# Relative values of an attention stage in blocks of eight queries; the row maximum turned and spread in two halves

## What was changed

Relative values are made for 8 queries at once: 64 stationary columns (8 queries x 8 heads) and 128 moving columns (8 table rows x 16), written to 64 partitions of a PSUM tile of two banks; VectorE picks the diagonal in eight operations instead of four, and the copy out of PSUM is twice as long. The PSUM bank comes from the tile in which the maximum is turned: it holds four 128-column blocks instead of eight, so the two halves of the maximum follow one another through it, and their steps are spread between the score steps.

```diff
-TVA, TVB = 132, 510
+TVA, TVB = 136, 510
-    ros = sb("ros", [P, 8, 4, DK])
+    ros = sb("ros", [P, 8, 8, DK])
-    tps = ps("tps", [P, 8, P])
-    ro = ps("ro", [P, 8, 4, DK])
+    tps = ps("tps", [P, 4, P])
+    ro = ps("ro", [P, 8, 8, DK])
...
             for q in range(8):
-                for c in range(4):
-                    l = 16 * q + 4 * c
-                    u0 = table_column(k * P - l - 3 - LOWEST)
-                    nc.tensor.matmul(ro[32 * c:32 * c + 32, q].rearrange("p j d -> p (j d)"),
-                                     prob[:, q // 4, l % 64 // 4].rearrange("p h l -> p (h l)"),
-                                     tvs[:, u0:u0 + 4, :].rearrange("p j d -> p (j d)"),
-                                     start=(m == 0 and q == 0), stop=False, skip_group_check=True)
+                for c in range(2):
+                    l = 16 * q + 8 * c
+                    u0 = table_column(k * P - l - 7 - LOWEST)
+                    nc.tensor.matmul(ro[64 * c:64 * c + 64, q].rearrange("p j d -> p (j d)"),
+                                     prob[:, q // 4, l % 64 // 4:l % 64 // 4 + 2].rearrange("p b h l -> p (b h l)"),
+                                     tvs[:, u0:u0 + 8, :].rearrange("p j d -> p (j d)"),
+                                     start=(m == 0 and q % 4 == 0), stop=False, skip_group_check=True)
...
-    def turn_max(pe, g):
-        pe.wait_ge(S["mxd"], START + (g + 1) * NI)
-        pe.wait_ge(S["mb"], START + g * 2)
-        pe.wait_ge(S["pvt"], START + g - 1)
+    def turn_max(pe, g, half):
+        if half == 0:
+            pe.wait_ge(S["mxd"], START + (g + 1) * NI)
+            pe.wait_ge(S["mb"], START + g * 2)
+            pe.wait_ge(S["pvt"], START + g - 1)
+        else:
+            pe.wait_ge(S["mcol"], START + g * 2 + 1)
...
+        for c in range(4 * half, 4 * half + 4):
+            last = nc.tensor.transpose(tps[:, c % 4, :], lanes[:, c * P:(c + 1) * P], cst[:, C_ID:C_ID + P])
+        last.then_inc(S["turned"], 1)
...
+    def spread_max(pe, g, half):
+        pe.wait_ge(S["mcol"], START + g * 2 + 2)
+        if half:
+            pe.wait_ge(S["mb"], START + g * 2 + 1)
+        for c in range(4 * half, 4 * half + 4):
+            last = nc.tensor.transpose(tps[:, c % 4, :], mcol[:, c:c + 1].to_broadcast([P, P]), cst[:, C_ID:C_ID + P])
+        last.then_inc(S["mbp"], 1)
...
-                    if ahead and j == NI - NX + 1:
-                        turn_max(pe, gg + 1)
-                    step(gg, i, j, ahead)
-                    step(gg, i, j + 1, ahead)
-                    if ahead and j == NI - NX + 1:
-                        spread_max(pe, gg + 1)
+                    for u in range(2):
+                        if ahead and j == NI - NX + 1:
+                            turn_max(pe, gg + 1, u)
+                        if ahead and j == NI - NX + 3:
+                            spread_max(pe, gg + 1, u)
+                        step(gg, i, j + u, ahead)
...
-                    if ahead and j == NI - NX + 4:
-                        max_out(gg + 1, 1 - g2)
+                    if ahead and 3 <= j - NI + NX <= 4:
+                        max_out(gg + 1, 1 - g2, j - NI + NX - 3)
...
-                for j in range(1, 4):
-                    dve.wait_ge(S["rsum"], START + gg * 4 + j)
+                for j in range(1, 8):
+                    dve.wait_ge(S["rsum"], START + gg * 8 + j)
                     nc.vector.scalar_tensor_tensor(rsum[:], ros[:, :, j, :], own[:, j:j + 1], rsum[:], ALU.mult, ALU.add).then_inc(S["rsum"], 1)
...
-                    if ahead and j == NI - NX + 1:
-                        query_max(gg + 1)
+                    if ahead and 1 <= j - NI + NX <= 2:
+                        query_max(gg + 1, j - NI + NX - 1)
...
-    consts[p, C_MASKV + 3 - p % 4] = 1
+    consts[p, C_MASKV + 7 - (p // 32 % 2 * 4 + p % 4)] = 1
```

More of the change, by code:

```diff
@@ L972, in table_column @@
     def table_column(u):
-        return u if u < P + 1 else u + (REL if u + 3 < TVB + 3 else 0) - TVB + TVA
+        return u if u < P + 1 else u + (REL if u < TVB else 0) - TVB + TVA
     def score_step(gg, j):
@@ L1041, in values @@
         last.then_inc(S["used"], 1)
-    def turn_max(pe, g):
-        pe.wait_ge(S["mxd"], START + (g + 1) * NI)
-        pe.wait_ge(S["mb"], START + g * 2)
-        pe.wait_ge(S["pvt"], START + g - 1)
-        lanes = mx[:].rearrange("p a b h l -> p (a b h l)")
[L1049 to L1060, removed]
+    def turn_max(pe, g, half):
[5 more added lines that the diff above has]
+            pe.wait_ge(S["mcol"], START + g * 2 + 1)
+        lanes = mx[:].rearrange("p a b h l -> p (a b h l)")
+        for c in range(4 * half, 4 * half + 4):
[8 more added lines that the diff above has]
+        last.then_inc(S["mbp"], 1)
     def turn_sums(pe, gg, more):
@@ L1174, in _ @@
                 scores(pe, 0, 0, 0, m)
-            turn_max(pe, 0)
-            spread_max(pe, 0)
+            for half in range(2):
+                turn_max(pe, 0, half)
+            for half in range(2):
+                spread_max(pe, 0, half)
             for m in range(NX):
@@ L1192, in exps, with max_out @@
                 nc.scalar.activation(slot(g2, USE[m]), slot(g2, USE[m]), ACT.Exp).then_inc(S["prob"], 1)
-            def max_out(g, g2):
-                if not isinstance(g, int) or g:
+            def max_out(g, g2, half):
+                if half == 0 and (not isinstance(g, int) or g):
                     act.wait_ge(S["sub"], START + (g - 1) * NI)
[L1197 to L1200, removed]
+                act.wait_ge(S["mbp"], START + g * 2 + half + 1)
+                nc.scalar.activation(mb[:, g2, half].rearrange("p b h l -> p (b h l)"),
+                                     tps[:].rearrange("p c l -> p (c l)"), ACT.Copy).then_inc(S["mb"], 1)
             def sums_out(gg):
                 act.wait_ge(S["used"], START + (gg + 1) * NI)
-                act.wait_ge(S["rsum"], START + gg * 4)
+                act.wait_ge(S["rsum"], START + gg * 8)
                 nc.scalar.activation(ros[:], ro[:], ACT.Copy).then_inc(S["rov"], 1)
@@ L1232, in _ @@
                 store_scores(0, 0, m, None)
-            max_out(0, 0)
+            for half in range(2):
+                max_out(0, 0, half)
             for m in range(NX):
@@ L1242, in store @@
             def store(gg):
-                pool.wait_ge(S["rsum"], START + gg * 4 + 4)
+                pool.wait_ge(S["rsum"], START + gg * 8 + 8)
                 for c in range(4):
@@ L1272, in subtract, with query_max @@
                 nc.vector.tensor_tensor(tile, tile, mb[:, g2], ALU.subtract).then_inc(S["sub"], 1)
[L1274 to L1277, removed]
+            def query_max(g, half):
+                dve.wait_ge(S["turned"], START + g * 2 + half + 1)
+                nc.vector.tensor_reduce(mcol[:, 4 * half:4 * half + 4], tps[:], AX_X, ALU.max).then_inc(S["mcol"], 1)
             def diagonal(g, g2):
@@ L1317, in _ @@
             diagonal(1, 1)
-            own = cst[:, C_MASKV:C_MASKV + 4]
+            own = cst[:, C_MASKV:C_MASKV + 8]
             dve.wait_ge(S["split"], START + 3)
@@ L1321, in _ @@
                 running_max(0, 0, m)
-            query_max(0)
+            for half in range(2):
+                query_max(0, half)
             for m in range(SUB_LEAD):
```

## The computation

```python
Q, K, V = ...                                   # [2, 16 heads, 2048, 16]
rel_pos = jnp.arange(L)[None, :] - jnp.arange(L)[:, None] + (MAX_LEN - 1)   # MAX_LEN = 256
rel_k = relative_k[rel_pos]                     # tables of 511 rows of 16
rel_v = relative_v[rel_pos]
scores = jnp.einsum('bhld,bhrd->bhlr', Q, K) * scale
scores = scores + jnp.einsum('bhld,lrd->bhlr', Q, rel_k)
attn = jax.nn.softmax(scores, axis=-1)
out = jnp.einsum('bhlr,bhrd->bhld', attn, V)
out = out + jnp.einsum('bhlr,lrd->bhld', attn, rel_v)
```

## The kernel as it stood

| | |
|---|---|
| time, median of 3 runs | 4145.8 us |
| profiled execution: its time / its span | 4162.49 us / 4160.8 us |
| mean granted TensorE clock, share of full speed | 0.902 |
| TensorE (PE) busy | 3065.3 us, 74%, 89,508 matmul records |
| weight load (PEld) busy | 2537.3 us, 61% |
| VectorE (DVE) busy | 3081.9 us, 74% |
| ScalarE (ACT) busy | 2272.8 us, 55% |
| GpSimd (POOL) busy | 815.9 us, 20% |
| relative-value products (L1030): records / busy | 30,720 / 578.1 us |
| value products (L1039): records / busy | 16,384 / 649.1 us |
| idle of PE before L1030, of it "issue" | 90.3 us, 76.8 us |

### Profiler output for the unedited kernel

How to read it: one execution, slowest core, us unless ns; L and a number is a source line. 1 busy time by engine, 2 the same in 40 slices (tenths; PEclk the granted TensorE clock), 3 DMA queues, 4 the chain that set the end, 5 groups by cost and what they waited for, 6 DMA issues and landing times. The chain is left out here.

```text
span 4160.8 us, 213517 instructions
## 1 busy us (share of the span) xinstructions
PE 3065.3 (74%) x89508; PEld 2537.3 (61%) x89508; DVE 3081.9 (74%) x3648; ACT 2272.8 (55%) x2665; POOL 815.9 (20%) x1300
## 2 busy tenths in 40 slices
PE   3775663602888888878888888888888789888623
PEld 1333442402677777767777766777777678777512
DVE  3665552195998888998888899888889998888612
ACT  1111220022777667777766677776667777666500
POOL 0112223120121122121122212211221221122210
PEclk9887776755899999999999999999999999999856
DMA  5665111214444444444444445444444444444243
GB/s 98 147 155 158 54 56 45 97 54 148 135 131 123 120 115 120 124 134 128 124 118 117 117 123 133 126 122 120 114 115 127 129 131 126 119 118 117 55 146 101
DMA packets 570024, 482.60 MB, mean 116 GB/s; under 512 B 204614, under 2 KB 437311, under 8 KB 568853
## 3 DMA queue, kind: packets, MB, share of 16 engines
q1 hardware_dynamic: 525974, 446.17, 39.5%
q0 software_dynamic: 38912, 19.01, 1.8%
q10 hardware_dynamic: 4224, 4.19, 0.3%
HBM read 394.07 MB, written 77.23 MB: 113 GB/s over the span
## 5 line engine op out<-in xcount | busy, mean ns | idle before, releaser
L1188 ACT ACTIVATE slots<-spp 128x1024 f32<-128x1024 f32 x1024 | 1049.0, 1026 | 813.2 <-PE spp L992 812.0
L1266 DVE TENSOR_TENSOR mxr<-mxr,slots 128x1024 f32<-128x1024 f32 x896 | 1092.4, 1219 | 252.2 <-ACT slots L1188 247.9
L1272 DVE TENSOR_TENSOR slots<-slots,mb 128x1024 f32<-128x1024 f32 x1024 | 1245.0, 1217 | 41.8 <-ACT mb L1199 37.9
L1192 ACT ACTIVATE slots<-slots 128x1024 f32<-128x1024 f32 x1024 | 1083.0, 1059 | 2.6 <-DVE slots L1272 2.1
L1247 POOL DMA_DIRECT2D relative_sums<-rsum x1024 | 576.7, 563 | 2456.2 <-DVE rsum L1293 2308.7
L992 PE MATMUL spp<-qst,kt 102*128 102x64 bf16 x16384 | 676.1, 195 | 244.5 <-DMA kt<-in_sel 196.4
L1001 PE MATMUL spp<-qbd,tks 128*128 128x64 f16 x23040 | 788.5, 192 | 66.7 <-issue 65.2
L1039 PE MATMUL pvps<-slots,vt 128*17 128x128 f32 x16384 | 649.1, 276 | 191.8 <-ACT slots L1192 82.5
L992 PEld LDWEIGHTS spp<-qst,kt 102*128 102x128 bf16 x16384 | 567.1, 99 | 350.5 <-issue 346.3
L1001 PEld LDWEIGHTS spp<-qbd,tks 128*128 128x128 f16 x23040 | 732.1, 97 | 77.4 <-issue 76.6
L1030 PE MATMUL ro<-tvs,slots 128*32 128x64 f32 x30720 | 578.1, 222 | 90.3 <-issue 76.8
(11 more groups left out here) (168 smaller groups left out, 2299.7 us busy)
## 6 DMA issues: line engine op xcount, KB each, us to landing
kt<-k_parts SPq DMA_DIRECT2D x1024, 192.0 KB
vt<-v_rows SPq DMA_DIRECT2D x1024, 68.0 KB, 2.5
qbd<-q_pair SPq DMA_DIRECT2D x128, 256.0 KB
kt<-in_sel SPq DMA_DIRECT2D x1024, 12.0 KB
relative_sums<-rsum POOLq DMA_DIRECT2D x1024, 4.0 KB, 2.4
v_rows<-vs SPq DMA_DIRECT2D x48, 272.0 KB, 3.6
q_parts<-part SPq DMA_DIRECT2D x96, 128.0 KB, 2.0
k_parts<-part SPq DMA_DIRECT2D x96, 128.0 KB, 2.0
```

Source lines behind the costliest of these rows:

```text
L1188: nc.scalar.activation(slot(g2, SCORE[m]), spp[:, m % 2], ACT.Copy).then_inc(S["stored"], 1)
L1192: nc.scalar.activation(slot(g2, USE[m]), slot(g2, USE[m]), ACT.Exp).then_inc(S["prob"], 1)
L1266: nc.vector.tensor_tensor(mx[:], mx[:], slot(g2, SCORE[m]), ALU.max).then_inc(S["mxd"], 1)
L1272: nc.vector.tensor_tensor(tile, tile, mb[:, g2], ALU.subtract).then_inc(S["sub"], 1)
```

## On the chip

Change in run time: +1.4%.

The changed kernel takes 4216.5 us (median of 4 runs, 4209.7 to 4217.2), the kernel before 4148.8 us on the same chip: a ratio of 1.0137, 95% interval 1.0118 to 1.0156. It is slower, as forecast, but by 1.4% and not by 8%.

A forecast was written before the change was run, and what follows sets the result against it. The prediction took TensorE to set the pace of the attention stage away from the edges, and summed 4146 + 410 - 50 - 50 + 25 + 10 = 4490 us, with 4360 to 4600 in 8 cases of 10.

The forecast's parts named there:

- the loss in the array: Relative-value products: a block grows from 0.89 to 1.75 us, 0.85 us more for each of 480 blocks, 410 us on TensorE.
- the term for the saved instructions: TensorE in the attention stage: fewer instructions save part of the issue gaps, about 50 us taken off.
- TensorE's own work sets the pace away from the edges: Attention stage: TensorE, busy 264 of 300 us and losing about 30 us to issue, sets the pace away from the edges.
- VectorE would hide about 50 us in the first groups of each chain: First groups of the four chains: few band tiles, VectorE paces them, so about 50 us of added array work hide.
- The longer tail: VectorE: seven multiply-adds a group instead of three, 1.4 us x 64 groups, counting only where VectorE paces, about 25 us added.
- the longer copy: ScalarE's copy of the sums grows from 0.6 to about 1.0 us, of which perhaps 10 us show.
- the halved maximum: Turning the maximum in halves only moves waits; no time was added for it.
- The rival: Relative-value blocks: 13.9 ns is paid per instruction, so blocks halve, 215 us less, about 100 let through, about 4045 us; faster 0.07.

## Afterwards

### Why the prediction was wrong: the idle time on issue was the limit, not a residue

The forecast was 4490 us; 4216.5 us was measured. The direction was right, and so was the loss in the array, if a little small. Wrong was what paced the kernel before, and with it the term for the saved instructions: about 50 us were to be taken off, and the idle time on "issue" that went was 243 us, all there was.

**The main cause of what was measured.** Before the change the inner groups of the attention stage (the 7th to 14th of the 16 groups of each of the four chains, nearly all with nine band tiles) ran at the rate at which TensorE was given instructions, 64 a us, matmuls and weight loads together, while the array stood idle for 36 us of every 300. The 8-query blocks halve the relative-value products and so bring 148,296 instead of 179,016 instructions, which lifts that limit, and they double the array's work on them, which sets up another one at almost the same height: an inner group took 47.7 us before and 48.3 us after. Each half of the trade was seen alone. With 8-query products cut to half of their moving columns (half the relative values left out), hence the new number of instructions with about the old array work, the ratio to the kernel before was 0.9605. With everything of the change but the products it was 1.0056, and with the whole change, on another chip, 1.0137. So fewer instructions are worth about 4.5 points, some 190 us of 4149, and the doubled array work costs about 5.3 points, some 220 us. The 4.5 points are a lower bound: in the kernel with half the columns a block still took 1.08 us against 0.92, and VectorE was busy for 280 of 300 us.

Point by point:

- **A block would grow from 0.89 to 1.75 us, as twice the array work and only two products side by side.** Right in kind, and too small in size: the median block takes 1.90 us for 32 records, 0.92 before, so the array's part is 0.98 x 480 = 470 us where 410 was forecast. (The busy time of the line grew only by 381 us, from 578.1 to 958.7, because late instructions had stretched it before.) "TensorEngine Tiling (Array Packing)" of the Trainium skill, section "Available Configurations", lists four tiles of 128x32 and two of 128x64; the trace agrees, with 13.9 ns for a record of 64 columns at 32 stationary columns and 59 ns for one of 128 columns at 64.
- **"Fewer instructions should save part of the issue gaps, about 50 us".** This is the step that failed, with the one it rests on, that TensorE's own work sets the pace away from the edges. TensorE's idle time fell by 277 us, from 1095.5 to 818.7 us, and its part on "issue" from 243 to 0.3 us. Other products gained too, as late instructions had stretched them: the busy time of the value products fell by 74 us (649.1 to 575.5) and that of the relative scores by 27 us (788.5 to 761.9). The forecast read the 30 us of "issue" in a stretch of 300 as an overhead on top of a busy engine, of which a share would go with a share of the instructions. In truth it was the slack of an engine whose instructions come too slowly: once the array works slower than they come, all of it goes. It also means that the term before it could not be added in full: array work that fills idle time costs nothing.
- **What shows that it is the supply of instructions.** Splitting the 4-query products of the kernel before into halves of 32 columns made the kernel 20.6% slower (5025.5 against 4168.8 us, in one run), with TensorE idle for 1638 us, 856 of them on "issue", and 65.5 instructions a us in an inner stretch, the old rate; the array's part in that, 0.41 us more for each of 480 blocks, is about 195 us at most. Splitting the 8-query products into halves, which restores the old number of instructions with the doubled array work, brought only 20 us of idle time on "issue" back: 61.1 a us, TensorE busy 299 of 300 us in an inner stretch, and 1.0255 times the time before. So the number alone does not make the gaps; the number over the array's time does. A split of the 8-query products in four took 5457.7 us with TensorE idle for 1 us of 300 in an inner stretch, as the array did not go below 35 ns a record, and settled nothing on the supply.
- **VectorE would hide about 50 us in the first groups of each chain.** Not seen as told. In the attention stage TensorE's waits for VectorE and ScalarE were 120 us before and 116 us after, so hardly any work went in there. What hid the added work was the idle time on "issue", and 34 us of waits for transfers. The groups outside the 7th to 14th of each chain grew by 39 us together, those inside by 17 us.
- **The longer tail (+25 us), the longer copy (+10 us), the halved maximum (only moves waits).** VectorE's busy time grew by 90.7 us, the 1.4 us a group of the forecast. All of these together gave 1.0056, about 23 us. But the halved maximum alone gave 1.0031, about 13 us, where nothing was forecast, and about 10 us are left for tail and copy, where 35 were. The rest of the change, 0.8% or some 34 us, is the balance of the products. The 10 and the 34 us are differences of ratios that were taken on different chips, each good to about 0.2 points.
- **The rival: the price is for each instruction and not for streaming.** Inside a block it is wrong, since the block took twice as long and not half. Over an inner group it describes the kernel before: 300 us for 19,287 instructions are 15.6 ns each, and 15.3 ns with the products split in two. But it is no price that the engine asks for each: in a block of before 128 instructions pass in 0.92 us, 7.2 ns each.

What stays open: why 256 instructions take 3.9 us to come. The packet of 256 itself takes about 1.0 us. Whether the key and value loads on the same DMA engines set the rest was not tried; the split of the 4-query products speaks against a large part, as the DMA engines moved 90 GB/s there and not 118 while the rate stayed (65.5 and 64.3 a us).

### What to carry to other kernels

Divide the instructions of a stretch (matmuls and weight loads both) by its length before pricing a change of TensorE's products: when that rate stays the same in a kernel that holds more instructions for like work, here 64 a us with 3,076 and with 4,228 in a group, and "issue" gaps stand inside runs of like products, at distances of 256 instructions, the array is not the limit, and work may be added to it up to that idle time. Price each limit for the whole group, 3,076 instructions at 64 a us against the array's time, take the larger, and only then the difference. The best form of such a change lowers both: fewer instructions without twice the columns took 4% off here, in a kernel that leaves out half of the relative values and so shows only what such a form would be worth.

### What the runs showed of the hardware that was not expected

- In the four kernels whose inner groups idled on "issue" (before; split in two; all but the products; the halved maximum alone), TensorE's instructions came at 62.3 to 64.8 a us, averaged over these groups (single groups: 58 to 69). In the kernel with the 8-query products split in two they came at 60.5 a us, and TensorE idled 0.5 us of a group. Stretches with groups near the ends of a chain are slower even with idle time on "issue": 58.1 a us at 2800 to 3100 us in the kernel of before split in two.
- With 64 stationary columns in float32 a record took no less than 32 to 35 ns of its block: 59 ns at 128 moving columns, 32 and 34 ns at 64 (2.06 us for 64 records, 1.08 us for 32), 35 ns at 32. With 32 stationary columns and four groups side by side it was 13.9 ns at 64 columns, and at 32 columns about 10 ns (92 records in 1.13 us, of which the last is 0.20 us long). The weight load of such a record is 138 ns long with 64 columns and 110 ns with 32.
